# One region of rows per expert for all images in the mixture-of-experts stage of a conv, attention and MoE kernel

### Which function is being tuned?

```
x = x + conv4x4(group_norm(x))                    # one fixed filter, depthwise
t = tokens(x)                                     # 16 x 256 tokens of 128
t = t + attention(layer_norm(t))                  # 8 heads of 16, 256 keys
u = layer_norm(t)
logits = u @ router_w.T + router_b                # 8 experts, the best two per token
w = softmax(the two best logits)
h1, h2 = split(u @ fc1_w[e].T + fc1_b[e])         # 256 each
y[e] = (silu(h1) * h2) @ fc2_w[e].T + fc2_b[e]
t = t + w[0] * y[e0] + w[1] * y[e1]
out = images(t)
```

### What was edited?

All 16 images now share one region per expert, so that there are 71 tiles. The first 41 tiles hold full tiles of rows of images 0 to 11 and may be loaded before the rows of images 12 to 15 have arrived. The others come in an order worked out on the chip from up to 24 stretches of rows. The table of tiles is laid out with one tile per partition, turned by a transpose on PE and copied to two rows by ACT. The pads are written once, behind the first eight row loads. Four row sends of the last images go ahead of the first scatter, where one did. Four images instead of six are combined inside the tile loop, and the eight left of the first twelve wait on VectorE until the last scatter has been issued.

```diff
-TILES = sum(tiles_of(n) for _, n in STAGES)
+TILES = tiles_of(IMAGES)
+FIRST_DONE = tiles_of(STAGES[0][1])
+SURE = -(-(STAGES[0][1] * HW * 2 - EXPERTS * (P - 1)) // P)
+SEGMENTS = 3 * EXPERTS
-CAPACITY = tuple(n * HW + P for _, n in STAGES)
-CHUNK_ROWS = tuple(EXPERTS * rows + SPARE * P for rows in CAPACITY)
+CAPACITY = IMAGES * HW + P
+ALL_ROWS = EXPERTS * CAPACITY + SPARE * P
...
-FINISH_AT = (66, 68, 70, 72, 74, 76)
+FINISH_AT = (66, 68, 70, 72)
+AT_ONCE = 4
...
-            def pads(c):
-                sp.wait_ge(pads_known, c + 1)
-                sp.load(pad_regs, pad_row[0:1, c, :])
+            def pads():
+                sp.wait_ge(pads_known, 1)
+                sp.load(pad_regs, pad_row[0:1, :])
                 for e in range(EXPERTS):
-                    at = sp.snap(pad_regs[e], min_val=0, max_val=sum(CHUNK_ROWS) - P)
+                    at = sp.snap(pad_regs[e], min_val=0, max_val=ALL_ROWS - P)
                     sp.dma_start(rows_d[bass.ds(at, P), :], pad_rows[:, e, :]).then_inc(pad_out, 16)
             def load(s, ring, k):
                 at_least(sp, xdT_ps, s - (ROWS_RING - 1))
                 at_least(sp, index_ready, s - (ROWS_RING - 1))
-                at = sp.snap(row_regs[k], min_val=0, max_val=sum(CHUNK_ROWS) - P)
+                at = sp.snap(row_regs[k], min_val=0, max_val=ALL_ROWS - P)
                 sp.dma_start(xd[:, ring, :], rows_d[bass.ds(at, P), :]).then_inc(xd_in[ring], 16)
             def read_rows(first, count):
-                sp.load(row_regs[0:count], row_of[0:1, bass.ds(first, count)])
-            sp.wait_ge(pad_set, 3)
-            pads(0)
+                sp.load(row_regs[0:count], table[1:2, bass.ds(first, count)])
             for b in range(LAST_BATCH[0] + 1):
                 wait_dispatched(sp, b)
-            sp.wait_ge(pad_out, EXPERTS * 16)
             sp.wait_ge(conv_ps, IMAGES)
             sp.wait_ge(route_ready, 1)
             read_rows(0, ROWS_RING)
             for s in range(ROWS_RING):
                 load(s, s, s)
-            turns = tiles_before(1) // ROWS_RING - 1
+            sp.wait_ge(pad_set, 3)
+            pads()
+            turns = SURE // ROWS_RING - 1
             with sp.Fori(0, turns) as turn:
                 read_rows(turn * ROWS_RING + ROWS_RING, ROWS_RING)
                 for u in range(ROWS_RING):
                     load(turn * ROWS_RING + (ROWS_RING + u), u, u)
+            reads = {s: ROWS_RING for s in range((turns + 1) * ROWS_RING, TILES, ROWS_RING)}
+            reads[SURE // ROWS_RING * ROWS_RING] = SURE % ROWS_RING
+            reads[SURE] = ROWS_RING - SURE % ROWS_RING
+            base = 0
             for s in range((turns + 1) * ROWS_RING, TILES):
-                if s % ROWS_RING == 0:
-                    if s + ROWS_RING > tiles_before(1) >= s:
-                        pads(1)
-                        wait_dispatched(sp, LAST_BATCH[1])
-                        sp.wait_ge(pad_out, 2 * EXPERTS * 16)
-                        sp.wait_ge(route_ready, 2)
-                    read_rows(s, min(ROWS_RING, TILES - s))
+                if s == SURE:
+                    wait_dispatched(sp, LAST_BATCH[1])
+                    sp.wait_ge(pad_out, EXPERTS * 16)
+                    sp.wait_ge(route_ready, 2)
+                if reads.get(s):
+                    read_rows(s, min(reads[s], TILES - s))
+                    base = s
                 if s == FINISH_FROM + ROWS_RING:
                     sp.wait_ge(chunk_out, 1)
-                    for n in range(FINISH_RING):
-                        fetch(n, n)
-                n = (s - FINISH_AT[0] - ROWS_RING + 1) // 2
-                if s - ROWS_RING + 1 in FINISH_AT and n + FINISH_RING < EARLY:
-                    sp.wait_ge(moe_ready, (n + 1) * HALVES)
-                    fetch(n + FINISH_RING, n)
-                load(s, s % ROWS_RING, s % ROWS_RING)
+                    for n in range(EARLY):
+                        fetch(n)
+                load(s, s % ROWS_RING, s - base)
             for n in range(EARLY, STAGES[0][1]):
-                fetch(n, last_slot(n))
+                fetch(n)
             for n in range(EARLY):
                 image_out(n)
             sp.wait_ge(chunk_out, 2)
             for n in range(STAGES[0][1], IMAGES):
-                fetch(n, last_slot(n))
+                fetch(n)
             for n in range(EARLY, IMAGES):
                 image_out(n)
             sp.wait_ge(res_out, IMAGES * 16)
...
@@ -858,13 +849,16 @@
             ranks_of_choices(LAST_BATCH[1])
             slots_to_integers(LAST_BATCH[1])
-            straight = tiles_before(1) + LATER
+            straight = FIRST_DONE + LATER
+            last_rows = 2 * HALVES * STAGES[1][1]
+            for j in range(AT_ONCE):
+                dispatch(LAST_BATCH[1], j)
             for s in range(straight):
-                if s % DISPATCH_EVERY == 0 and s // DISPATCH_EVERY < 2 * HALVES * STAGES[1][1]:
-                    dispatch(LAST_BATCH[1], s // DISPATCH_EVERY)
+                if s % DISPATCH_EVERY == 0 and AT_ONCE + s // DISPATCH_EVERY < last_rows:
+                    dispatch(LAST_BATCH[1], AT_ONCE + s // DISPATCH_EVERY)
                 scatter(s, s % RESULT_RING)
-            for s in range(straight - RESULT_RING, tiles_before(1)):
+            for s in range(straight - RESULT_RING, FIRST_DONE):
                 pool.wait_ge(y_out[s % RESULT_RING], (s // RESULT_RING + 1) * 16)
             pool.sem_inc(chunk_out, 1)
             turns = (TILES - straight) // RESULT_RING
@@ -873,6 +867,7 @@
                     scatter(turn * RESULT_RING + (straight + u), (straight + u) % RESULT_RING)
             for s in range(straight + turns * RESULT_RING, TILES):
                 scatter(s, s % RESULT_RING)
+            pool.sem_inc(last_sent, 1)
             for b in range(RESULT_RING):
                 pool.wait_ge(y_out[b], (TILES + RESULT_RING - 1 - b) // RESULT_RING * 16)
             pool.sem_inc(chunk_out, 1)
...
@@ -1034,6 +1029,14 @@
             run_bodies(ac, body, between)
+            def tile_table(c, there):
+                first, end = ((0, SURE), (SURE, TILES))[c]
+                ac.wait_ge(tiles_turned, c + 1)
+                copy(table[:, first:end], there[0:2, first:end]).then_inc(route_ready, 1)
+            tile_table(0, bank[3])
             def results(n, there):
                 ac.wait_ge(res_ps, n + 1)
@@ -1045,6 +1048,8 @@
                 ring = at(0, 2)[1]
                 if inside(1):
                     ac.wait_ge(xdT_ps, s + 2)
+                if isinstance(s, int) and s == TABLE_TURNED:
+                    tile_table(1, bank[2 + 1 - ring][:, P:2 * P])
                 if finish(0):
...
             def rows_of_experts(c):
                 end = r_next[:, LAST_BATCH[c], :]
-                dve.tensor_copy(pad_row[:, c, :], end).then_inc(pads_known, 1)
-                then(dve.tensor_tensor(r_count[:, :], end, region[:, c * EXPERTS:(c + 1) * EXPERTS], ALU.subtract))
-                then(dve.tensor_scalar(r_n[:, :], r_count[:, :], float(P - 1), None, ALU.add))
-                then(dve.tensor_scalar(r_n[:, :], r_n[:, :], 7, 7, ALU.logical_shift_right, ALU.logical_shift_left))
-                then(dve.tensor_copy(r_rows[:, :], r_n[:, :]))
-                then(dve.tensor_tensor_scan(r_end[:, :], ones_e[:, :], r_rows[:, :], float(tiles_before(c) * P), ALU.mult, ALU.add))
-                then(dve.tensor_scalar(r_step[:, :], r_rows[:, :], -1.0, float(CAPACITY[c]), ALU.mult, ALU.add))
+                upto = bound[:, (2 + c) * EXPERTS:(3 + c) * EXPERTS]
+                then(dve.tensor_tensor(r_count[:, :], end, region, ALU.subtract))
+                then(dve.tensor_scalar(r_n[:, 1, :], r_count[:, :], float(P - 1), None, ALU.add))
+                if c == 0:
+                    then(dve.tensor_copy(r_n[:, 0, :], r_count[:, :]))
+                then(dve.tensor_scalar(r_n[:, c:, :], r_n[:, c:, :], 7, 7, ALU.logical_shift_right, ALU.logical_shift_left))
+                then(dve.tensor_copy(r_rows[:, c:, :], r_n[:, c:, :]))
+                if c == 0:
+                    then(dve.tensor_tensor(bound[:, EXPERTS:2 * EXPERTS], r_rows[:, 0, :], region, ALU.add))
+                then(dve.tensor_tensor(upto, r_rows[:, 1, :], region, ALU.add))
+            def tile_table(c):
+                at, count = (0, SURE)[c], (EXPERTS, SEGMENTS)[c]
+                then(dve.tensor_tensor(r_length[:, 0:count], bound[:, EXPERTS:EXPERTS + count], bound[:, 0:count], ALU.subtract))
+                then(dve.tensor_tensor_scan(r_end[:, 0:count], ones_s[:, 0:count], r_length[:, 0:count], 0.0, ALU.mult, ALU.add))
+                joins = count - c
+                then(dve.tensor_tensor(r_change[:, 1, 0:joins], bound[:, 1:joins + 1], bound[:, EXPERTS:EXPERTS + joins], ALU.subtract))
+                if c == 1:
+                    then(dve.tensor_scalar(r_change[:, 1, joins:count], bound[:, EXPERTS + joins:EXPERTS + count], -1.0,
```

(126 more changed lines are left out.)

24 lines of the change are left out of this document (10 added, 14 removed).

### What did one profiled run look like?

The page is one execution under the profiler, slowest core; times in us unless marked ns, Lnnn a source line. Parts: engine busy times, 40 slices in busy tenths (PEclk is TensorE's granted clock), DMA queues, the critical chain, the costliest instruction groups (busy, mean ns, idle before and its releaser), DMA issues.

```text
span 428.8 us, 9254 instructions
## 1 busy us (share of the span) xinstructions
PE 350.8 (82%) x2621; PEld 246.8 (58%) x2622; DVE 302.5 (71%) x801; ACT 228.8 (53%) x606; POOL 231.4 (54%) x318
## 2 busy tenths in 40 slices
PE   0797588999999999987887627889999979999631
PEld 0686345677767677754654413557676657677410
DVE  4844547888878988886663616878888848899741
ACT  1374245677777767754665313445556535656521
POOL 4281213333332567768758760677777755555730
PEclk9999759999999999997898856999999989999855
DMA  7955587665666667766511312233333322357342
GB/s 241 275 150 158 148 212 182 174 172 157 177 186 193 192 186 197 214 188 188 141 32 39 87 38 55 69 85 96 87 92 91 118 78 82 108 154 240 122 151 76
DMA packets 60375, 60.37 MB, mean 141 GB/s; under 512 B 7624, under 2 KB 51792, under 8 KB 60336
## 3 DMA queue, kind: packets, MB, share of 16 engines
q1 hardware_dynamic: 55792, 50.55, 42.4%
q0 software_dynamic: 4544, 9.35, 6.5%
HBM read 35.96 MB, written 23.90 MB: 140 GB/s over the span
## 4 chain that ended last, share of the span: by engine, by line
PE 50%; DVE 12%; DMA 12%; POOL 9%; issue 6%; SPq 6%; ACT 3%; DVEq 0%; POOLq 0%; ACTq 0%
PE score_pair L1836 14%; PE bank L1849 7%; POOL rows_d L754 5%; PE bank L1621 5%; DMA parts_d<-qk_parts 4%; SPq L544 4%; PE bank L1831 4%; PE bank L1628 3%; DVE neg_max L1319 3%; DMA qk_rows<-parts_d 3%; PE score_pair L1576 2%; PE bank L1679 2%; PE max_pair L1595 2%; PE bank L1674 2%; PE max_pair L1827 2%
## 5 line engine op out<-in xcount | busy, mean ns | idle before, releaser
L1319 DVE TENSOR_REDUCE neg_max<-max_pair 128x4 f32<-128x1024 f32 x64 | 78.2, 1222 | 41.6 <-PE max_pair L1595 41.4
L855 POOL DMA_INDIRECT results_d<-qk_parts,y_index x78 | 80.4, 1031 | 39.7 <-ACT y_index L889 18.4
L1836 PE MATMUL score_pair<-w,x_all 128*128 x156 | 82.8, 614 | 0.0
L934 ACT ACTIVATE probs<-score_pair 128x1024 f32<-128x1024 f32 x64 | 65.5, 1023 | 29.6 <-PE score_pair L1581 29.1
L754 POOL DMA_INDIRECT rows_d<-ln_all,slot x64 | 64.5, 1008 | 17.7 <-issue 13.5
L1849 PEld LDWEIGHTS bank<-w,x_all 128*128 128x128 f32 x312 | 47.3, 193 | 36.8 <-issue 36.1
L1061 ACT ACTIVATE x_all<-x_all 128x256 f32<-128x256 f32 x78 | 32.5, 416 | 60.5 <-DVE x_all L1479 57.8
L1479 DVE TENSOR_TENSOR x_all<-score_pair,b 128x512 f32<-128x512 f32 x78 | 53.8, 690 | 10.7 <-PE score_pair L1836 7.4
L1849 PE MATMUL bank<-w,x_all 128*128 x312 | 48.0, 277 | 0.1
L1497 DVE TENSOR_TENSOR x_all<-x_all 128x256 f32<-128x256 f32 x78 | 33.2, 425 | 16.7 <-ACT x_all L1061 15.6
L1360 DVE TENSOR_SCALAR ln<-tok,mv,rs 128x128 f32<-128x128 f32 x64 | 31.3, 533 | 12.1 <-POOL rs L818 9.4
(11 more groups left out here) (168 smaller groups left out, 663.6 us busy)
## 6 DMA issues: line engine op xcount, KB each, us to landing
qk_rows<-parts_d SPq DMA_DIRECT2D x128, 128.0 KB
parts_d<-qk_parts SPq DMA_DIRECT2D x32, 256.0 KB
x_all<-rows_d SPq DMA_DIRECT2D x78, 64.5 KB
qk_rows<-results_d SPq DMA_DIRECT2D x16, 256.0 KB, 4.0
x_all<-in_x_dram SPq DMA_DIRECT2D x4, 512.0 KB, 6.3
parts_d<-qk_parts SPq DMA_DIRECT2D x16, 128.0 KB
b<-in_L_ffn_fc_b_dram SPq DMA_DIRECT2D x8, 256.0 KB, 5.0
out_dram<-ln_all SPq DMA_DIRECT2D x16, 128.0 KB
```

The lines of the kernel that those rows point to most:

```text
L855: pool.indirect_dma_start(results_d, bass.IndirectOffsetOnAxis(ap=y_index[:, ring:ring + 1], axis=0), y_sb[:, ring, :], None).then_inc(y_o ...
L934: nc.scalar.activation(probs[:, 2 * p:2 * p + 2, :, :].rearrange("p o a t -> p (o a t)"), score_pair[:, :, :].rearrange("p o t -> p (o t)" ...
L1319: dve.tensor_reduce(neg_max[:, (r + ahead) % RING, :, :, p], max_pair[:, :, :].rearrange("p o (a j) -> p o a j", a=HALVES), AX.X, ALU.max, ...
L1836: pe.matmul(bank[ring][:, :], xdT[:, ring, :], w1[:, bass.ds(e, 1), :].rearrange("p o f -> p (o f)"), start=True, stop=True).then_inc(fc1_ ...
```

### How fast was the old version?

| | |
|---|---|
| time, median of 3 (lowest, highest) | 426.82 us (423.2, 429.64) |
| time of the profiled execution, its span | 430.73 us, 428.8 us |
| PE, PEld busy | 350.8 us (82%), 246.8 us (58%) |
| DVE busy | 302.5 us (71%) |
| ACT busy | 228.8 us (53%) |
| POOL busy | 231.4 us (54%) |
| scatters of results, L855 | 78, 1031 ns each |
| row sends, L754 | 64, 1008 ns each |

### What did the forecast say?

The prediction took the expert stage's fixed pace of 1.63 us per tile to bound the kernel. Its terms, 11.4 + 5.0 + 1.1 - 1.0 = 16.5 us, took 426.8 to 410.3 us; it predicted 410.5 us, range 405 to 416 us.

### Did it help?

Change in run time: -3.2%.

| | before | changed |
|---|---|---|
| time, median (lowest, highest) | 426.66 us (423.2, 429.64), 4 runs | 412.4 us (412.2, 413.95), 4 runs |
| ratio, 95% interval | | 0.9676 (0.9627 to 0.9726) |
| time of the profiled execution, its span | 430.73 us, 428.8 us | 412.39 us, 410.5 us |
| tiles | 78 | 71 |

The change took 14.3 us by the medians and 18.3 us by the two profiled spans. Ratios leave disturbed runs out, so they need not be the quotient of the medians.

What follows compares the result with a forecast made beforehand.

Steps and rivals of the forecast that it cites:

- the seven tiles that are no longer run: Expert stage's tile loop: 7 of 78 tiles left out, each shortening the span by one 1.63 us pace, 11.4 us gained.
- This stop: Tile 48, where transposes waited for rows behind the second part's pads: all 5.0 us of it were to go.
- after the change the pads are out at the first tiles: Start of the tile loop: early pads and landed late-image rows before tile 41's load would save all 5.0 us.
- The end: Last scatter to last combine: 14.9 us would become 13.8 us with VectorE quiet, a gain of 1.1 us.
- reading one row of 5.47 us as a fixed cost: Last scatter: its issue stretched to 5.47 us while VectorE combined; about 1 us was expected with VectorE quiet.
- The table's way over TensorE and ScalarE: After the first stage's last image: table transpose and copy start the first loads later, 1 us allowed as loss.
- The rival with 424.8 us: Loads held up at tile 41 return 5.0 us, eight deferred images add 8.4 us: 2.0 us gained; within 2%, chance 0.05.

### Why was the prediction right, with two terms that missed?

The prediction was 410.5 us (405 to 416), and 412.4 us was measured. The main cause of the gain is the seven tiles that are no longer run. They were priced at 7 x 1.63 = 11.4 us, one pace of the tile loop each. With seven tiles run twice in the changed kernel, the time went back to 422.81 us, a ratio of 0.9949 to the kernel before, where the change alone has 0.9676: 11.6 us (8.5 to 14.7 us by the intervals) of the 13.8 us that this ratio stands for. The first-to-last transposes of the traces say 11.4 us.

In the kernel before, TensorE waited at tile 48 for rows that stood behind the second part's pad stores. This stop was priced at 5.0 us. It did go: the tiles there come at the pace of 1.63 us in the changed kernel. With only the pads moved forward in the kernel before, its trace is 5.1 us shorter between first and last transpose, but the time was only 1.5 us shorter (between 3.6 us shorter and 0.6 us longer). So in time the 5.0 us are not shown. The step that failed is what came next, "after the change the pads are out at the first tiles", taken as free. The pad stores now keep SyncE's queue for 4.05 us in front of the load of tile 8. That load stops TensorE for 4.80 us where 1.63 us is usual, and then two tiles run at half the clock, 6.3 us in all over three paces. Not all of that is the pads: with the pad stores spread over eight loads, VectorE's eight operations on the second table still held tile 10 for 4.28 us, 2.6 us over the pace. That leaves 3.7 us for the pads. The kernel before had pauses of its own in those tiles: its larger table held VectorE from 283.39 to 284.44 us, and TensorE waited for it until 284.68 us, where tile 13 came 3.33 us after tile 12.

```profile
284.68 0.32 PE L1827 MATMUL max_pair<-first_consts,x_all 128*128 128x128 f32 x1 [0.91 <-DVE row_of L1271]
```

The net over the first 16 tiles is 2.7 us slower. So by the traces more than half of the stop was only moved: 5.0 - 2.7 = 2.3 us are left of it. With the seven tiles back, 2.2 us are left of the gain, which agrees, though its interval touches zero.

That the pads are the cause of the stop at tile 8 is shown: with one pad store behind each of eight loads it is gone. But that kernel was no faster, 412.05 us against 412.4 us. With tiles 0 to 16 done 3.6 us sooner, tiles 30 to 36 waited 2.9 us for slots of the result ring, as GpSimd needs 3.8 us for two scatters and a row send and TensorE 3.27 us for two tiles. The prediction had no term for that. As the trace reads it, GpSimd is a second limit just behind the first; no run tested it.

The end was priced at 1.1 us of gain: while VectorE is quiet the last scatter was to be issued in about 1 us, and not in the 5.47 us that one row of the kernel before has. The step that failed is reading one row of 5.47 us as a fixed cost. In the changed kernel the same issue took 1.11 us with combines running beside it. Without VectorE's wait for it, it took 1.08 us and the kernel 411.22 us, a ratio of 0.9629, inside the changed kernel's interval of 0.9627 to 0.9726. In the kernel before with its pads moved forward and no such wait, it took 1.01 us. From last scatter to end there are 19.7 to 19.8 us in each of these three, so the end gained nothing. (It is 20.6 us with the wait added to the kernel before and 20.5 us with the seven tiles back.) In the two profiled spans the end differs by 4.4 us, which is most of why they differ by 18.3 us where the medians differ by 14.3 us.

Eight images instead of six are combined behind the loop, and that does show: the last combine starts 12.65 us after the last scatter in the changed kernel, and 10.75 us after it in the kernel before with its pads moved forward. But from there to the end of the span it is 7.0 us against 9.0 us, so the whole is the same. Why the part behind the last combine is shorter is open.

The table's way over TensorE and ScalarE was priced at 1 us. That allowance came from no row, and it held. From the start of the first stage's last row send to the first row load there are 4.6 us in the changed kernel (252.90 to 257.54 us) and in the four variants of it, and 3.5 us in the kernel before (253.97 to 257.45 us) and its two variants: 4.64 against 3.48 us, so 1.2 us. The two profiled kernels do not differ in their first transpose (259.49 and 259.39 us), because that last send came 1.1 us earlier in the changed kernel's profiled execution. Over its variants the send lay between 250.8 and 254.1 us, and why it moves is open.

The corrected sum is 11.4 + 5.0 - 2.7 - 1.2 + 0 = 12.5 us. It lies inside 11.7 to 15.9 us, which the ratio's interval gives, and 1.3 us below its middle, which no run explains. So the forecast of 16.5 us less was too high by its two missed terms, 2.7 and 1.1 us, and its range was wide enough for both. The rival with 424.8 us (a stop at tile 41, where the first rows of the late images are loaded, and 8.4 us for eight images combined at the end) fell: neither those rows nor the table held up tile 41, which came 1.64 us after tile 40, and the end did not grow.

### What carries over to other kernels?

Count tiles first: in this kernel, work left out of a loop that runs at a steady pace was worth that pace for each tile, and running seven tiles twice priced it. When a wait is moved forward, look at what stands behind it in the same queue at its new place, and ask which engine is the next to limit before counting the wait as gained. A single row far above the median of its group is to be priced only when a second execution has it too.

### What did the runs show of the hardware?

One execution had an indirect DMA issue of 5.47 us beside combines on VectorE, with 0.96 to 1.11 us for the last issue in all seven other profiled kernels, which also had combines beside it. The Trainium skill, "SBUF — State Buffer", section "Who interferes with whom", says that a VectorE instruction with two inputs in SBUF contends with a GpSimd instruction that reads SBUF, and that issue order decides which of two such instructions blocks. The combines have two such inputs, and the 5.47 us end at 410.14 us, 0.3 us after VectorE's last instruction of that stretch. Whether the issue of a DMA is such a read no run shows. The other seven kernels show the overlap without a stretch, so by that rule alone it cannot be forecast, and what sets it off is open.

Ahead of its eight combines behind the loop, VectorE in the changed kernel waits for a semaphore that GpSimd raises behind the last scatter, and yet the first combine starts at 389.94 us and the last scatter's row at 390.81 us. With the same wait in the kernel before, the first combine is released by GpSimd's queue at 403.03 us and the last scatter's row starts at 404.10 us:

```profile
403.03 0.61 DVE L1459 SCALAR_TENSOR_TENSOR tok<-qk_rows,weight,tok 128x128 f32<-128x128 f32 x2 [0.58 <-POOLq L877]
...
404.10 0.96 POOL L856 DMA_INDIRECT results_d<-qk_parts,y_index  x1 [0.30 <-issue]
```

So in these traces the row of an indirect DMA starts about 1 us later than the point at which the next instruction of that queue raised its semaphore.

The stop at tile 8 of the changed kernel, 4.80 us from transpose to transpose, was followed by a granted clock of 0.50, and the next two tiles came 3.26 and 3.13 us apart, 3.1 us more than two paces. In the same kernel without VectorE's wait, a stop of 4.86 us at the same tile was followed by 1.69 us to the next, with the clock at 1.00:

```profile
274.35 0.33 PE L1827 MATMUL max_pair<-first_consts,x_all 128*128 128x128 f32 x1 [3.07 <-DMA x_all<-rows_d]
...
276.04 0.27 PE L1827 MATMUL max_pair<-first_consts,x_all 128*128 128x128 f32 x1
...
279.26 0.27 PE L1810 MATMUL max_pair<-first_consts,r_tile 128*2 128x128 f32 x1 [1.42 <-DVE r_tile L1254]
279.37 0.27 PE L1827 MATMUL max_pair<-first_consts,x_all 128*128 128x128 f32 x1
```

Tile 10 then still came 3.33 us after tile 9, as TensorE waited for the table. So tiles 8 to 10 took 5.0 us over three paces at full clock, and 6.3 us where the clock fell: by this comparison the slow spell cost 1.3 us and not 3.1 us, as the table's work ran inside it. (With the seven tiles back the clock fell too, and it was 5.7 us.) Equal stops led to either clock, and what decides it no run here shows.
